# Product keys on one Trainium2 core: the order of selection, joins and matrix products within a round

## The chip, the cores and the metric

The kernel runs on 1 core of one Trainium2 chip, as one program. The metric is the device time of one execution in microseconds (us). A core has five engines that each work through a queue of their own, in order: TensorE (PE, matrix products; its weight loads are shown as PEld), VectorE (DVE), ScalarE (ACT), GpSimdE (POOL) and SyncE (SP). They wait for one another by semaphores.

## The reference, cut to what matters

The reference is a stack of eight layers on x of shape 8 x 256 x 128 (2048 tokens of 128 numbers), each added to x after a layer norm. Layers 6 and 8 are product-key layers, and they are what the change touches. Cut to its core, with b * n = 256 tokens at a time in the kernel:

```
# h = 8 heads, nk = 32 keys per half, k = 8 picked, ne = 1024 experts
xn  = batch norm of inputs (over all tokens)
q   = (xn @ w_q.T) -> 2 halves x 8 heads x 128
sim = einsum('pbnhd,hkpd->pbnhk', q, keys)          # 2 x 8 x 32 scores per token
s, i = top_k(sim, 8)                                # best 8 of 32, in each half
all_scores = sx[..., :, None] + sy[..., None, :]    # 64 sums
all_idx    = ix[..., :, None] * nk + iy[..., None, :]
scores, pk = top_k(all_scores, 8)                   # best 8 sums, and their experts
idx = take_along_axis(all_idx, pk)
o   = gelu(inputs . key_in[idx]) * softmax(scores)
out = sum over heads and picks of o * key_out[idx]
```

## The kernel before

The program is a row of stages. Each of the stages keeps x transposed in SBUF (`k.xT`) and ends with a barrier of all engines. `product_keys` is a stage that stands twice, as the fifth and the seventh of those listed in `STAGES`. It begins with the layer norm and the batch norm, and then works in eight rounds (`PAIRS`), each for a pair of 128 tokens, 256 tokens in all. The engines' queues are written out by hand; the order of the calls in each engine's block is the order in which it issues them.

A round p has these parts. PE computes the scores (`sim`, with the keys and `w_q` multiplied beforehand into `k.M`), and ACT copies them out of PSUM (`sims_out`). DVE looks for the best 8 of 32 in each half (`top_keys`, then `top_numbers` for the indices, one call for each 128 tokens). POOL forms 20 candidate sums (`sums`) and the numbers that go with them (`keys`), DVE finds the best 8 sums (`top_sums`), ACT copies the positions (`positions`), and DVE turns positions into expert numbers (`pick`, `experts`), which ACT splits into a high part (of 16) and a low part (of 64) (`split_out`). PE transposes the parts and the shares (`turn`), ACT copies them (`turned_parts_out`), and DVE makes low-order shares (`low_part`), rows by high part (`share_rows`) and one-hots by low part (`one_hot`, in two halves of 64 tokens, a = 0 and 1). PE multiplies one with the other (`outer`, 256 small products in four quarters, in two PSUM buffers), ACT copies the high-order part of a quarter (`high_out_of`), and DVE adds the low-order part (`join`): this is W, the weight of every expert for every token. Apart from that, PE computes all 1024 inner products with `key_in` (`activations`, four groups t = 0 to 3 in two PSUM banks) and ACT applies Gelu to them into G (`gelus`). POOL multiplies W by G (`weigh`, two halves), PE multiplies the result by `key_out` and adds x (`out`), and ACT writes the new x (`new_x`).

PE's banks A0 and A0 + 1 are used by `sim` and `activations` in turn; the semaphores `a_mm` and `a_used` count these uses, and `sim_use(p)` and `gelu_use(p)` say which use is whose. `last(p, n)` is true in the last n rounds. In the kernel before, DVE, ACT, POOL and PE run the selection two rounds ahead: while round p's outer products run, DVE looks for the keys of round p + 2. Two rounds of selection therefore stand ahead of the loop.

Of the kernel before, what the change touches and what calls it, by code (L numbers as in the profile page):

```python
# [1631 lines left out]
def product_keys(nc, k):  # L1632
# [5 lines left out]
    with ctx:  # L1638
# [18 lines left out]
        rows = sb("rows", [128, 2, HI, 128], F16)  # L1657
        high_part_of = sb("high_part_of", [128, 2, HI, QW])
        onehot = sb("onehot", [128, 2, LOW, OW], F16)
        G, WG = sb("G", [128, HI, 128]), sb("WG", [128, HI, 128])  # L1660
        A0, TB, O0, XB = 0, 2, 3, 7
        bn, bn_rstd, low_made, numbers_made, eps_set = sem("bn"), sem("bn_rstd"), sem("low_made"), sem("numbers_made"), sem("eps_set")
        xn_ready, a_mm, a_used, tops_ready, topi_ready = sem("xn_ready"), sem("a_mm"), sem("a_used"), sem("tops_ready"), sem("topi_ready")
# [8 lines left out]
        def wait(e, s, v):  # L1672
            if v > 0:
                e.wait_ge(s, v)

        def last(p, n=1):

            return p + n >= PAIRS

        def sim_use(p):  # L1680

            return 2 * p if p < 2 else 6 * p - 8

        def gelu_use(p):

            return 6 * p + 6 - (4 if last(p) else 2 if last(p, 2) else 0)

        def pair(p):

# [2 lines left out]
        with nc.Block() as block:  # L1692
            @block.tensor
            def _(e):
# [11 lines left out]
                def activations(p):  # L1706

                    for t in range(4):
                        wait(e, a_used, gelu_use(p) + t - 1)
                        for j in range(4):  # L1710
                            for r in range(2):
                                mm = e.matmul(k.bank[A0 + t % 2][r * LOW:(r + 1) * LOW, j * 128:(j + 1) * 128],  # L1712
                                              k.key_inT[:, (4 * t + j) * LOW:(4 * t + j + 1) * LOW],
                                              k.zT[:, p * PW + r * 128:p * PW + (r + 1) * 128], start=True, stop=True)
                        mm.then_inc(a_mm, 1)
# [42 lines left out]
                e.wait_ge(ln.z_ready, NC)  # L1758
                sim(0)
                sim(1)  # L1760
                sim(2)
                turn(0)
                activations(0)
                for p in range(PAIRS):
                    outer(p, 0)
                    outer(p, 1)
                    if not last(p):
                        turn(p + 1)
                    if not last(p, 3):
                        sim(p + 3)  # L1770
                    if not last(p):
                        activations(p + 1)
                    out(p)

            @block.scalar
            def _(e):
# [24 lines left out]
                        wait(e, a_mm, sim_use(p) + t + 1)  # L1801
                        e.activation(sims[:, t, :], k.bank[A0 + t][:, :], ACT.Copy).then_inc(a_used, 1)  # L1802

                def gelus(p):
                    wait(e, wg_ready, 2 * p)
                    for t in range(4):
                        wait(e, a_mm, gelu_use(p) + t + 1)
                        e.activation(G[:, 4 * t:4 * t + 4, :], k.bank[A0 + t % 2].rearrange("p (a n) -> p a n", a=4),
                                     ACT.Gelu).then_inc(a_used, 1)

                def numbers(p):
# [44 lines left out]
                normalise(2)  # L1856
                positions(0)
                exponentials(0)
                split_out(0)
                turned_parts_out(0)  # L1860
                numbers(1)
                sims_out(2)
                normalise(3)
                gelus(0)
                positions(1)
                for p in range(PAIRS):
                    if not last(p):
                        exponentials(p + 1)
                    high_out_of(p, 0, 0)
                    high_out_of(p, 0, 1)  # L1870
                    if not last(p):
                        split_out(p + 1)
                    high_out_of(p, 1, 0)
                    high_out_of(p, 1, 1)
                    if not last(p):
                        turned_parts_out(p + 1)
                    if not last(p, 2):
                        numbers(p + 2)
                    if not last(p, 3):
                        sims_out(p + 3)  # L1880
                    if not last(p, 4):
                        normalise(p + 4)
                    if not last(p):
                        gelus(p + 1)
                    if not last(p, 2):
                        positions(p + 2)
                    new_x(p)

            @block.gpsimd
            def _(e):  # L1890
                e.memset(bn_eps[:, :], BN_EPS).then_inc(eps_set, 1)
                e.wait_ge(eps_set, 1)
                e.tensor_copy(number[:, :, :], along(k.iota_f[:, 0:CAND], 128)).then_inc(numbers_made, 1)
                e.wait_ge(numbers_made, 1)

                def runs(x, y, out):

                    at = 0
                    for (x0, x1), (y0, y1) in RUNS:
                        nx, ny = x1 - x0, y1 - y0  # L1900
                        i = e.tensor_tensor(out(at, nx, ny), x[:, :, x0:x1].unsqueeze(3).broadcast_to([128, 2 * PH, nx, ny]),
                                            y[:, :, y0:y1].unsqueeze(2).broadcast_to([128, 2 * PH, nx, ny]), ALU.add)
                        at += nx * ny
                    return i

                def sums(p):
                    wait(e, tops_ready, p + 1)
                    wait(e, pos_ready, p)
                    runs(tops[:, 0, :, :], tops[:, 1, :, :],
                         lambda at, nx, ny: cand[:, :, at:at + nx * ny].rearrange("p h (a b) -> p h a b", a=nx)).then_inc(cand_ready, 1)  # L1910

                def keys(p):

                    wait(e, topf_ready, 2 * p + 2)
                    wait(e, picked, p)
                    runs(topf[:, 0, :, :], topf[:, 1, :, :],
                         lambda at, nx, ny: cand_key[:, at:at + nx * ny, :].rearrange("p (a b) h -> p h a b", a=nx)).then_inc(cand_key_ready, 1)

                def weigh(p, a):

                    half = slice(a * OW, (a + 1) * OW)
                    if a == 0:
                        wait(e, a_used, gelu_use(p) + 4)
                        if not last(p):
                            wait(e, share_ready, p + 2)
                    wait(e, joined, QUARTERS * p + 2 * a + 2)
                    e.tensor_tensor(WG[:, :, half], WG[:, :, half], G[:, :, half], ALU.mult).then_inc(wg_ready, 1)  # L1927

                sums(0)
                keys(0)  # L1930
                sums(1)
                keys(1)
                for p in range(PAIRS):
                    weigh(p, 0)
                    if not last(p, 2):
                        sums(p + 2)
                    weigh(p, 1)
                    if not last(p, 2):
                        keys(p + 2)

            @block.vector
            def _(e):
# [114 lines left out]

                    return WG[:, :, a * OW:(a + 1) * OW]

                def join(p, a):  # L2060

                    if a == 0:
                        wait(e, out_mm, p)
                    for q in range(2):
                        n = QUARTERS * p + 2 * a + q
                        wait(e, high_out, n + 1)
                        e.tensor_tensor(weights(a)[:, :, q * QW:(q + 1) * QW],  # L2067
                                        k.psum[:, O0 + 2 * q:O0 + 2 * q + 2, :].rearrange("p b (n s j) -> p s j (b n)", s=2, j=HI)[:, 1],
                                        high_part_of[:, q, :, :], ALU.add).then_inc(joined, 1)

                top_keys(0)
                top_numbers(0, 0)
# [1 line left out]
                top_sums(0)  # L2074
                e.wait_ge(low_made, 1)
                e.wait_ge(numbers_made, 1)
                top_keys(1)
                pick(0)
                experts(0)
                top_numbers(1, 0)  # L2080
                top_numbers(1, 1)
                low_part(0)
                top_sums(1)
                for p in range(PAIRS):
                    share_rows(p)
                    one_hot(p, 0)
                    one_hot(p, 1)
                    if not last(p):
                        pick(p + 1)
                    join(p, 0)  # L2090
                    if not last(p):
                        experts(p + 1)
                    if not last(p, 2):
                        top_keys(p + 2)
                        top_numbers(p + 2, 0)
                    join(p, 1)
                    if not last(p, 2):
# [78 lines left out]
```

## Time and profile before

| | us |
|---|---|
| median of 3 runs | 1392.2 |
| lowest and highest | 1390.47, 1394.51 |
| the profiled execution | 1394.6 |
| its span, from the first to the last instruction | 1392.5 |
| PE busy | 1098.5 |
| DVE busy | 1075.0 |
| ACT busy | 632.6 |
| POOL busy | 531.2 |

The busy times are sums over the whole program of one profiled execution. The mean granted clock of TensorE was 0.803 of full speed. The share of an engine's busy time is an average over stages that have different limits, so it says little on the two stages of the change; the views by stage and by instruction say more. In a timeline, an instruction's row may carry, in brackets, the idle time of its engine ahead of it and what ended that.

### The profile page before, as it was taken

The page shows a single profiled execution, that of the slowest core. Times are in us where ns is not written, and L with a number is a line of the kernel's source. Part 1 is how long each engine was busy: PE and PEld are TensorE (multiplying, and loading weights), DVE is VectorE, ACT ScalarE, POOL GpSimd, SP SyncE. Part 2 cuts the span into 40 slices and gives each one's busy share as a digit, 9 for nine tenths or more (in the row PEclk, how much of TensorE's full clock was granted, in tenths as well). Part 3 has the DMA queues.
Part 4 walks back from the last instruction along what each step waited for, and adds up shares of the span by engine and source line. Part 5 has one row for each costly group of instructions (what it writes and reads, how often), then busy time and mean ns, then how long its engine had stood idle before and what let it go on. Part 6 is the DMA issues. An engine that isn't in the chain of part 4 may idle for free. (4 is left out here: it accounts for less than half of the span.)

```text
span 1392.5 us, 25937 instructions
## 1 busy us (share of the span) xinstructions
PE 1098.5 (79%) x8921; PEld 740.7 (53%) x8921; DVE 1075.0 (77%) x3603; ACT 632.6 (45%) x1048; POOL 531.2 (38%) x459
## 2 busy tenths in 40 slices
PE   6579985788887997454999998866666459998897
PEld 2337762233335773113888888812222148887897
DVE  4649986767528995959989997269999598999981
ACT  4357764144565775343333333165554433333330
POOL 2238984000024993312222222129998122222211
PEclk9789995599998998766677667678999756667777
DMA  7000006222000000000000000000000000000001
GB/s 192 1 0 1 0 1 145 39 47 43 8 0 1 1 0 0 0 0 1 2 2 3 2 2 2 1 0 1 0 0 0 1 1 2 2 2 2 2 2 31
DMA packets 29362, 18.89 MB, mean 14 GB/s; under 512 B 2859, under 2 KB 28220, under 8 KB 29244
## 3 DMA queue, kind: packets, MB, share of 16 engines
q1 hardware_dynamic: 26072, 14.74, 5.2%
q10 hardware_dynamic: 3172, 2.62, 0.6%
q8 instruction: 68, 1.11, 0.3%
q14 instruction: 50, 0.41, 0.1%
HBM read 12.96 MB, written 4.19 MB: 12 GB/s over the span
## 5 line engine op out<-in xcount | busy, mean ns | idle before, releaser
L1739 PE MATMUL psum<-rows,onehot 64*64 64x32 f16 x4096 | 261.5, 296 | 4.8 <-DVE onehot L2053 4.8
L1739 PEld LDWEIGHTS psum<-rows,onehot 64*64 64x64 f16 x4096 | 259.6, 219 | 6.9 <-DVE onehot L2053 5.3
L1927 POOL TENSOR_TENSOR WG<-WG,G 128x1024 f32<-128x1024 f32 x32 | 75.5, 2360 | 361.8 <-DVE share L2033 274.5
L600 POOL TENSOR_TENSOR hl<-h,hcut 128x512 fp32r<-128x512 f32 x128 | 183.6, 1469 | 46.8 <-DVE hcut L130 46.8
L1433 POOL TENSOR_TENSOR Bu<-Bs,dtu 128x512 f32<-128x512 f32 x64 | 133.5, 2113 | 6.9 <-ACT Bs L1542 5.8
L1845 ACT ACTIVATE high_part_of<-psum 128x512 f32<-128x512 f32 x64 | 38.3, 599 | 178.7 <-PE psum L1739 178.7
L1712 PE MATMUL psum<-zT,key_inT 128*64 128x128 f32 x1024 | 79.5, 322 | 42.0 <-ACT sims L1802 25.7
L992 ACT ACTIVATE P<-psum 128x1024 f32<-128x1024 f32 x64 | 65.6, 1024 | 100.7 <-PE psum L1039 100.7
L130 DVE TENSOR_SCALAR hcut<-h 128x512 uint32<-128x512 uint32 x128 | 110.0, 900 | 0.0
L1712 PEld LDWEIGHTS psum<-zT,key_inT 128*64 128x64 f32 x1024 | 71.3, 166 | 61.4 <-ACT sims L1802 39.8
L680 ACT ACTIVATE h<-psum,smallT 128x512 f32<-128x512 f32 x128 | 85.2, 688 | 38.6 <-PE psum L138 38.6
L1144 DVE TENSOR_REDUCE m<-psum 128x2 f32<-128x512 f32 x128 | 81.2, 684 | 24.2 <-PE psum L1018 21.9
L1598 DVE TENSOR_TENSOR_SCAN h<-Ab,Bu 128x512 f32<-128x512 f32 x64 | 95.2, 1488 | 2.8 <-POOL Bu L1433 2.2
L2067 DVE TENSOR_TENSOR WG<-psum,high_part_of 128x512 f32<-128x512 f32 x64 | 42.9, 686 | 62.5 <-ACT high_part_of L1845 62.0
L778 DVE TENSOR_TENSOR h<-psum,h 128x512 f32<-128x512 f32 x128 | 81.9, 680 | 1.4 <-PE psum L628 1.4
L1979 DVE FIND_INDEX8 topi<-tops,sims 128x8 uint32<-128x32 f32 x512 | 83.0, 185 | 0.0
L688 ACT ACTIVATE hh<-hcut 128x512 fp32r<-128x512 f32 x128 | 73.8, 623 | 14.7 <-DVE hcut L130 14.7
L1703 PE MATMUL psum<-M,xn 128*128 128x512 f32 x64 | 55.9, 1025 | 28.8 <-ACT xn L1788 26.2
L1018 PE MATMUL psum<-slots 48*128 48x256 bf16 x256 | 53.4, 323 | 27.6 <-DVE m L1144 18.9
L1054 PE MATMUL psum<-P,Vh 128*32 128x256 f32 x512 | 71.6, 402 | 3.9 <-ACT P L992 2.9
L2053 DVE TENSOR_TENSOR onehot<-low_no,lowT 128x4096 f16<-128x4096 f16 x32 | 71.8, 2284 | 0.0
L1754 PE MATMUL psum<-WG,key_out 64*128 64x128 f32 x1024 | 66.7, 290 | 5.4 <-POOL WG L1927 5.4
(295 smaller groups left out, 2291.7 us busy)
## 6 DMA issues: line engine op xcount, KB each, us to landing
slots<-attention_parts SPq DMA_DIRECT2D x32, 96.0 KB
attention_parts<-parts ACTq DMA_DIRECT2D x18, 128.0 KB, 4.1
slots<-attention_parts SPq DMA_DIRECT2D x32, 64.0 KB
xin<-in_L_attn_a_x_dram SPq DMA_DIRECT2D x4, 256.0 KB, 4.3
w<-in_L_ffn_w_dram SPq DMA_DIRECT2D x1, 1024.0 KB, 5.7
key_out<-in_L_ffn_key_out_dram SPq DMA_DIRECT2D x2, 512.0 KB
slots<-attention_parts SPq DMA_DIRECT2D x32, 32.0 KB
out_dram<-xout SPq DMA_DIRECT2D x4, 256.0 KB, 2.9
```

The costliest lines, as they stand in the source:

```text
L130: return e.tensor_scalar(dst.bitcast(U32), src.bitcast(U32), CUT, CUT, ALU.logical_shift_right, ALU.logical_shift_left)
L600: e.tensor_tensor(hl[:, x % 4, s, :], h[:, x % 4, s, :], hcut[:, x % 4, s, :], ALU.subtract).then_inc(low_ready, 1)
L680: e.activation(h[:, x % 4, s, :], k.bank[j % 4][:, :], ACT.Relu, bias=k.b1[:, j:j + 1]).then_inc(h_ready, 1)
L688: e.activation(hh[:, x % 4, s, :], hcut[:, x % 4, s, :], ACT.Copy).then_inc(hh_ready, 1)
L778: e.tensor_tensor(h[:, x % 4, s, :], k.bank[W0 + x % 2][:, :], h[:, x % 4, s, :], ALU.mult).then_inc(hw_ready, 1)
L1144: e.tensor_reduce(m[:, g // 8, h:h + 2], k.bank[g % 2].rearrange("p (a t) -> p a t", a=2), AX.X, ALU.max)\
L1433: e.tensor_tensor(Bu[:, c, :], Bs[:, c, :], dtu[:, chunk(c)], ALU.mult).then_inc(bu_ready, 1)
L1598: e.tensor_tensor_scan(h[:, c, :], Ab[:, c, :], Bu[:, c, :], 0.0, ALU.mult, ALU.add).then_inc(h_ready, 1)
L1712: mm = e.matmul(k.bank[A0 + t % 2][r * LOW:(r + 1) * LOW, j * 128:(j + 1) * 128], k.key_inT[:, (4 * t + j) * LOW:(4 * t + j + 1) * LOW], k ...
L1739: mm = e.matmul(k.psum[half, O0 + n // 16, (n % 16) * 2 * HI:(n % 16 + 1) * 2 * HI], onehot[half, a, :, n], rows[half, :, :, a * OW + n], ...
L1927: e.tensor_tensor(WG[:, :, half], WG[:, :, half], G[:, :, half], ALU.mult).then_inc(wg_ready, 1)
L1979: i = e.max_index(topi[:, w, t * PH + h, :], tops[:, w, t * PH + h, :], sims[:, t, g:g + NK])
```

## The change

In the two product-key stages, every engine's queue gets another order. The instructions themselves are the same, except that G has two buffers.

- DVE: `top_numbers` and `top_sums` of round p + 1 (in place of p + 2) stand between the joins of round p, the four joins are called one by one (a quarter each), `pick` and `experts` of p + 1 stand ahead of the last join, and `top_keys(p + 2)` behind it.
- ACT: `numbers`, `positions` and `exponentials` of round p + 1 stand between the copies of round p's quarters; then follow `sims_out(p + 2)`, `normalise(p + 3)`, `split_out(p + 1)`, two Gelus, the copies of the transposed parts and two more Gelus.
- PE: behind the outer products come `sim(p + 2)` in place of `turn(p + 1)` and `sim(p + 3)`, then two groups of `activations`, `turn(p + 1)`, the other two groups, and `out(p)`.
- POOL: `sums(p + 1)` waits for the second one-hot of round p and stands ahead of the first `weigh`; `keys(p + 1)` stands between the two, and it is the second `weigh`, in place of the first, that waits for the shares of p + 1.
- Ahead of the loop stands one round of selection, and `top_keys(1)`.

```diff
-        G, WG = sb("G", [128, HI, 128]), sb("WG", [128, HI, 128])
+        G, WG = sb("G", [128, 2, HI, 128]), sb("WG", [128, HI, 128])
...
-            return 2 * p if p < 2 else 6 * p - 8
+            return 2 * p if p < 2 else 6 * p - 4
...
-            return 6 * p + 6 - (4 if last(p) else 2 if last(p, 2) else 0)
+            return 6 * p + 4 - (2 if last(p) else 0)
...
-                sim(2)
+                activations(0, range(4))
                 turn(0)
-                activations(0)
                 for p in range(PAIRS):
                     outer(p, 0)
                     outer(p, 1)
+                    if not last(p, 2):
+                        sim(p + 2)
                     if not last(p):
+                        activations(p + 1, (0, 1))
                         turn(p + 1)
-                    if not last(p, 3):
-                        sim(p + 3)
-                    if not last(p):
-                        activations(p + 1)
+                        activations(p + 1, (2, 3))
                     out(p)
...
-                def gelus(p):
-                    wait(e, wg_ready, 2 * p)
-                    for t in range(4):
+                def gelus(p, groups):
+                    wait(e, wg_ready, 2 * (p - 1))
+                    for t in groups:
...
                 positions(0)
                 exponentials(0)
+                gelus(0, range(4))
                 split_out(0)
                 turned_parts_out(0)
-                numbers(1)
-                sims_out(2)
-                normalise(3)
-                gelus(0)
-                positions(1)
                 for p in range(PAIRS):
-                    if not last(p):
-                        exponentials(p + 1)
                     high_out_of(p, 0, 0)
                     high_out_of(p, 0, 1)
                     if not last(p):
+                        numbers(p + 1)
+                    high_out_of(p, 1, 0)
+                    if not last(p):
+                        positions(p + 1)
+                        exponentials(p + 1)
+                    high_out_of(p, 1, 1)
+                    if not last(p, 2):
+                        sims_out(p + 2)
+                    if not last(p, 3):
+                        normalise(p + 3)
+                    if not last(p):
                         split_out(p + 1)
-                    high_out_of(p, 1, 0)
-                    high_out_of(p, 1, 1)
-                    if not last(p):
+                        gelus(p + 1, (0, 1))
                         turned_parts_out(p + 1)
-                    if not last(p, 2):
-                        numbers(p + 2)
-                    if not last(p, 3):
-                        sims_out(p + 3)
-                    if not last(p, 4):
-                        normalise(p + 4)
-                    if not last(p):
-                        gelus(p + 1)
-                    if not last(p, 2):
-                        positions(p + 2)
+                        gelus(p + 1, (2, 3))
                     new_x(p)
...
                     if a == 0:
                         wait(e, a_used, gelu_use(p) + 4)
-                        if not last(p):
-                            wait(e, share_ready, p + 2)
+                    elif not last(p):
+                        wait(e, share_ready, p + 2)
...
                 sums(0)
                 keys(0)
-                sums(1)
-                keys(1)
                 for p in range(PAIRS):
+                    if not last(p):
+                        wait(e, oh_ready, 2 * p + 2)
+                        sums(p + 1)
                     weigh(p, 0)
-                    if not last(p, 2):
-                        sums(p + 2)
+                    if not last(p):
+                        keys(p + 1)
                     weigh(p, 1)
-                    if not last(p, 2):
-                        keys(p + 2)
...
-                top_keys(1)
                 pick(0)
                 experts(0)
-                top_numbers(1, 0)
-                top_numbers(1, 1)
+                top_keys(1)
                 low_part(0)
-                top_sums(1)
                 for p in range(PAIRS):
                     share_rows(p)
                     one_hot(p, 0)
                     one_hot(p, 1)
                     if not last(p):
+                        top_numbers(p + 1, 0)
+                    join(p, 0, 0)
+                    if not last(p):
+                        top_numbers(p + 1, 1)
+                    join(p, 0, 1)
+                    if not last(p):
+                        top_sums(p + 1)
+                    join(p, 1, 0)
+                    if not last(p):
                         pick(p + 1)
-                    join(p, 0)
-                    if not last(p):
                         experts(p + 1)
+                    join(p, 1, 1)
                     if not last(p, 2):
                         top_keys(p + 2)
-                        top_numbers(p + 2, 0)
-                    join(p, 1)
-                    if not last(p, 2):
-                        top_numbers(p + 2, 1)
                     if not last(p):
                         low_part(p + 1)
-                    if not last(p, 2):
-                        top_sums(p + 2)
```

## Rows read from the trace of the kernel before

**Rows 1.** Busy time by stage: first search, rounds 0-5, round 6; rounds 0-5 again.

```profile
core 0: us, PE busy (x) PEld busy (x) DVE busy (x) ACT busy (x) POOL busy (x), PEclk, DMA share, GB/s
...
620.60:658.10 37.50, 14.29 (x77) 8.67 (x76) 36.58 (x307) 14.71 (x24) 8.88 (x16) 0.63 0.00 1
658.10:846.80 188.70, 173.52 (x2366) 156.55 (x2366) 173.97 (x997) 66.40 (x132) 45.37 (x60) 0.71 0.01 2
846.80:874.30 27.50, 26.69 (x395) 25.63 (x393) 20.26 (x22) 9.03 (x17) 4.72 (x2) 0.69 0.01 2
...
1142.50:1330.50 188.00, 172.78 (x2367) 156.12 (x2367) 173.66 (x997) 66.51 (x132) 45.39 (x60) 0.71 0.01 2
```

**Rows 2.** Timeline, DVE, round 3 to 4: start, us, line, out<-in, count, idle before.

```profile
749.43 4.49 DVE L2053 TENSOR_TENSOR onehot<-low_no,lowT 128x4096 f16<-128x4096 f16 x2
...
753.83 1.48 DVE L2004 TENSOR_TENSOR hit<-number,posf 128x2560 f16<-128x2560 f16 x1
...
758.85 0.69 DVE L2067 TENSOR_TENSOR WG<-psum,high_part_of 128x512 f32<-128x512 f32 x1
...
761.17 0.69 DVE L2067 TENSOR_TENSOR WG<-psum,high_part_of 128x512 f32<-128x512 f32 x1 [1.63 <-ACT high_part_of L1845]
761.78 0.39 DVE L2021 TENSOR_TENSOR expert_i<-hit 128x128 uint32<-128x128 f16 x1
...
763.29 3.08 DVE L1967 MAX8 tops<-sims 128x8 f32<-128x32 f32 x32
...
769.14 1.27 DVE L2067 TENSOR_TENSOR WG<-psum,high_part_of 128x512 f32<-128x512 f32 x2
...
772.91 0.27 DVE L2039 TENSOR_TENSOR shareT<-psum,shareT 128x128 f16<-128x128 f32 x1
773.10 1.38 DVE L1988 MAX8 best<-cand 128x8 f32<-128x20 f32 x16
...
777.23 1.22 DVE L2044 TENSOR_TENSOR at_high<-number,highT 128x2048 f16<-128x2048 f16 x1
...
780.69 4.49 DVE L2053 TENSOR_TENSOR onehot<-low_no,lowT 128x4096 f16<-128x4096 f16 x2
```

**Rows 3.** Timeline, PE: rounds 2 to 4, and the last round's out.

```profile
742.80 1.97 PE L1712 MATMUL psum<-zT,key_inT 128*64 128x128 f32 x32 [1.85 <-ACT sims L1802]
...
748.47 3.84 PE L1754 MATMUL psum<-WG,key_out 64*128 64x128 f32 x64
...
752.24 16.35 PE L1739 MATMUL psum<-rows,onehot 64*64 64x32 f16 x256
...
769.22 3.62 PE L1703 MATMUL psum<-M,xn 128*128 128x512 f32 x4
...
774.07 3.68 PE L1712 MATMUL psum<-zT,key_inT 128*64 128x128 f32 x32 [1.24 <-ACT sims L1802]
...
894.42 6.79 PE L1754 MATMUL psum<-WG,key_out 64*128 64x128 f32 x64 [2.68 <-POOL WG L1927]
```

**Rows 4.** Timeline, ACT, rounds 2 and 3.

```profile
743.99 1.28 ACT L1808 ACT_TABLE_LOAD   x1 [0.26 <-PE psum L1712]
...
745.28 1.09 ACT L1808 ACTIVATE G<-psum 128x512 f32<-128x512 f32 x2
...
760.54 0.60 ACT L1845 ACTIVATE high_part_of<-psum 128x512 f32<-128x512 f32 x1 [3.43 <-PE psum L1739]
...
773.02 0.31 ACT L1814 ACTIVATE topf<-topi 128x128 f16<-128x128 uint32 x1 [2.95 <-DVE topi L1979]
```

**Rows 5.** Timeline, ACT, ahead of the first round: the positions.

```profile
633.04 0.75 ACT L1820 ACTIVATE posf<-pos 128x128 f16<-128x128 uint32 x1 [1.94 <-DVE pos L1994]
```

**Rows 6.** Timeline, POOL's keys (round 3); POOL's weigh and DVE's at_high (round 6).

```profile
773.61 1.56 POOL L1901 TENSOR_TENSOR cand_key<-topf 128x128 f16<-128x128 f16 x4 [0.78 <-ACT topf L1815]
...
864.61 2.35 POOL L1927 TENSOR_TENSOR WG<-WG,G 128x1024 f32<-128x1024 f32 x1 [4.16 <-DVE WG L2067]
...
864.89 3.15 DVE L2044 TENSOR_TENSOR at_high<-number,highT 128x2048 f16<-128x2048 f16 x1
```

**Rows 7.** Busy time by stage: after the last outer products (columns as Rows 1).

```profile
890.50:901.70 11.20, 8.03 (x70) 7.52 (x68) 0.69 (x1) 1.04 (x3) 2.34 (x1) 0.55 0.00 1
```

More of the change, by code:

```diff
@@ L1704, in sim, with activations @@
                                  start=True, stop=True).then_inc(a_mm, 1)
-                def activations(p):
-                    for t in range(4):
+                def activations(p, groups):
+                    for t in groups:
                         wait(e, a_used, gelu_use(p) + t - 1)
@@ L1802, in sims_out @@
                         e.activation(sims[:, t, :], k.bank[A0 + t][:, :], ACT.Copy).then_inc(a_used, 1)
-                def gelus(p):
-                    wait(e, wg_ready, 2 * p)
-                    for t in range(4):
+                def gelus(p, groups):
+                    wait(e, wg_ready, 2 * (p - 1))
+                    for t in groups:
                         wait(e, a_mm, gelu_use(p) + t + 1)
-                        e.activation(G[:, 4 * t:4 * t + 4, :], k.bank[A0 + t % 2].rearrange("p (a n) -> p a n", a=4),
+                        e.activation(G[:, p % 2, 4 * t:4 * t + 4, :], k.bank[A0 + t % 2].rearrange("p (a n) -> p a n", a=4),
                                      ACT.Gelu).then_inc(a_used, 1)
@@ L1923, in weigh @@
                         wait(e, a_used, gelu_use(p) + 4)
-                        if not last(p):
-                            wait(e, share_ready, p + 2)
+                    elif not last(p):
+                        wait(e, share_ready, p + 2)
                     wait(e, joined, QUARTERS * p + 2 * a + 2)
-                    e.tensor_tensor(WG[:, :, half], WG[:, :, half], G[:, :, half], ALU.mult).then_inc(wg_ready, 1)
+                    e.tensor_tensor(WG[:, :, half], WG[:, :, half], G[:, p % 2, :, half], ALU.mult).then_inc(wg_ready, 1)
                 sums(0)
                 keys(0)
-                sums(1)
-                keys(1)
                 for p in range(PAIRS):
+                    if not last(p):
+                        wait(e, oh_ready, 2 * p + 2)
+                        sums(p + 1)
                     weigh(p, 0)
-                    if not last(p, 2):
-                        sums(p + 2)
+                    if not last(p):
+                        keys(p + 1)
                     weigh(p, 1)
-                    if not last(p, 2):
-                        keys(p + 2)
             @block.vector
@@ L2058, in weights, with join @@
                     return WG[:, :, a * OW:(a + 1) * OW]
-                def join(p, a):
-                    if a == 0:
+                def join(p, a, q):
+                    if a == 0 and q == 0:
                         wait(e, out_mm, p)
[L2064 to L2069, printed above, removed]
+                    wait(e, high_out, QUARTERS * p + 2 * a + q + 1)
+                    e.tensor_tensor(weights(a)[:, :, q * QW:(q + 1) * QW],
+                                    k.psum[:, O0 + 2 * q:O0 + 2 * q + 2, :].rearrange("p b (n s j) -> p s j (b n)", s=2, j=HI)[:, 1],
+                                    high_part_of[:, q, :, :], ALU.add).then_inc(joined, 1)
                 top_keys(0)
```

## The prediction

> **What bounds the kernel now.** I first read the busy shares by stage [rows 1]. The stage in question stands twice in the program. In each copy the rounds 0 to 5 take 188.7 and 188.0 us, 31.4 us a round, with DVE busy for 174 us of them and PE for 173. Neither engine is far from full, so the question is which queue closes the loop from one round to the next.
>
> That is answered by DVE's timeline over one round [rows 2]. The start of the one-hots moves from 749.43 to 780.69, a period of 31.26, and DVE is idle in it only for the 1.63 us ahead of the second join; the rest, start to start, is 29.6. So DVE's queue is the loop, and its only slack is the wait for the matrix products. PE's timeline [rows 3] is the second reading: after the outer products (16.35 us, then the transposes and 3.62 us of `sim`) PE waits for ACT's copy of `sims` (1.24 us at 774.07). Ahead of that copy ACT had itself waited 2.95 us for DVE's second `top_numbers` (773.02) [rows 4]. Then come two halves of `activations`, and `out` last (748.47, 3.84 us). `out` ends at 752.31 and the next outer products begin at 752.24, although DVE's first one-hot was ready at about 751.6. So PE's own chain ends half a microsecond after DVE's and both close the round together.
>
> The work before the first outer product is DVE alone: 36.6 of 37.5 us busy [rows 1]. DVE runs two rounds of selection there, while PE has little to do. At the other end DVE has next to nothing left: round 6 takes 27.5 us.
>
> **The change part by part.** No instruction is added to DVE's, PE's, ACT's or POOL's total, and no DMA is issued in this stage. Everything is order, so the sum has three terms per copy of the stage: the lead-in, the six full rounds, and round 6.
>
> *Lead-in.* Both `top_numbers(1)` halves and `top_sums(1)` leave it. From [rows 2], a half takes 2.58 (769.14 to 772.91 less two joins of 0.6), `top_sums` 4.13 (773.10 to 777.23): 2 x 2.58 + 4.13 = 9.29. `top_keys(1)` stays but goes behind `pick(0)`, so it no longer hides ACT's copy of the positions, 0.75 us [rows 5], which starts as the search ends. Net -8.55 us. The Gelu of pair 0, moved ahead of `split_out(0)`, runs while DVE is in `pick`, and I cost it at nothing; without that cover it would cost up to 1.28 + 2 x 1.09 a copy [rows 4]. Twice: **-17.1**.
>
> *A full round.* Let 0 be the start of `one_hot(p,1)`. PE starts `outer` at about 0.1 (estimate: the join follows its copy's end by 0.03 [rows 2, 4]). A quarter's copy starts 8.30 after the products' start for the second quarter (760.54 against 752.24) and the quarters are 4.03 to 4.1 apart; a join can start 0.63 after that. So joins may start at 5.0, 9.0, 13.1 and 17.1. DVE, with the pieces of [rows 2]:
> one-hot to 2.2; `top_numbers` half to 4.8; wait to 5.0, join to 5.6; half to 8.2; wait to 9.0, join to 9.6; `top_sums` to 13.8; join to 14.4; `pick` 5.02 (753.83 to 758.85) to 19.4; `experts` 1.51 to 20.9; last join to 21.5; `top_keys` 3.1 to 24.6; `low_part` 0.19 to 24.8; `share_rows` 3.46 to 28.3; first one-hot of the next round 2.2 to 30.5. The waits sum to 1.1 instead of 1.63, and one wait of DVE for itself (0.17) goes.
>
> Now what DVE waits for. `pick` needs the positions: searched at 13.6, copied by 14.4, a tie. ACT's exponential follows with its table load and ends near 16.0; the copy of the last quarter, queued behind it, is due at 16.5. `numbers(p+1)`, now ahead of the third quarter's copy, finds its indices at 8.2. POOL's `sums` has a new wait for the one-hots (2.3) with `weigh(p,0)` and `keys` queued behind; `weigh` can't start before 9.7 anyway, takes 2.35 and `keys` 1.56 [rows 6], so the keys are there at 13.7, before `pick`. The second `weigh` now waits for `share` and the last join, starts at 21.6 under `top_keys`, and ends near 24.0.
>
> The chain that ties with DVE is ACT's. PE's `outer` ends at E = 16.45; `sim` directly behind it ends at E+3.6; second copy of `sims` 0.6, `normalise` and `split_out` about 0.5 each (estimates from the 0.60 of a copy twice as wide), table load 1.28, two Gelus 1.09, the three transposed parts 0.6 (estimate, three small copies that overlap) [rows 4]: E+8.2 = 24.6, exactly when DVE comes to `low_part`. PE must have transposed them by E+7.6, behind two of the four `activations` groups. These two take 1.97 at the full clock (742.80) and 3.68 at half (774.07) [rows 3]. They now start at E+3.6 in place of about E+5.5, straight behind `sim`, which runs at half rate; so I take 2.7 between the ends. Then the transposes (0.9, estimate) end at E+7.2 and the tie stands; at 3.68 they end at E+8.2 and the parts come 0.9 late (0.2 of PE's and ACT's handovers included). Below nothing can be gained, since DVE is at `low_part` no sooner. Of the ten full rounds with a `sim`, two are slow now (3.68 here, 3.34 in the other copy); I take 0.2 a round, so a period of **30.7**.
>
> The rest of PE's queue: the other two groups wait for Gelus and end at E+9.0, and `out` (0.7 and 3.84) ends at E+13.5 = 30.0, 0.6 before PE is needed. So PE leaves the loop, just. The second buffer of G lets Gelus start before `weigh` is done; here they would hardly have waited. Six rounds: 6 x 30.7 = 184.2 in place of 188.7 and 188.0: **-8.3**.
>
> *Round 6* now does the selection of round 7, apart from `top_keys`. DVE is done with the last join at 21.5 and waits for the transposed parts: without `sim`, ACT starts at the split (E+4.3), +1.28 +1.09 +0.6 = E+7.3, 23.8; then 0.19 + 3.46 + 2.2 give 29.6, and I add 0.3 for a collision with POOL below: 29.9 against 27.5, in both copies: **+4.8**. Round 7 is unchanged.
>
> Sum: -17.1 - 8.3 + 4.8 = -20.6. The profiled execution took 1394.6 us (span 1392.5); 1374.0 on that basis. The median of the runs is 1392.2, 2.4 lower, which gives 1371.6; I say **1372**.
>
> **A lock between DVE and POOL.** A row shows the danger: at_high takes 1.22 us [rows 2] but 3.15 at 864.89 [rows 6], when `weigh` had just begun on POOL. So an overlap costs DVE 1.93 us. The order of the change keeps them apart in full rounds by the 3.1 us of `top_keys`, against 2.35 of `weigh`; in round 6, where `top_keys` is missing, DVE's wait for ACT does it, nearly. The Trainium skill (SBUF — State Buffer, section "SBUF: two separate sides") says that the two engines share one pair of ports under an exclusive lock, held for a whole instruction, which a DVE operation with two SBUF inputs also takes; the 3.15 us row agrees. By that page POOL's `keys`, which now end at 13.7, would also hold up the subtraction that ends `top_sums` at 13.6, by at most one of their four adds. By the row alone I count nothing for it; by the page it is up to 0.4 us a round and 1377 instead of 1372.
>
> **The rivals.**
> *The transposed parts come late* (0.14) in every round. ACT now puts a table load and two Gelus ahead of them, PE two groups of products. For: the tie; against: the products have run at the full clock in eight of ten such rounds. At 0.9 a round, of which 0.2 is in the forecast, 12 x 0.7 = 8 us less gain: 1380.
> *The round stays as long as it is* (0.10), that is, the reordering does not free PE's chain, because sims, Gelus and `out` still follow one another behind the outer products: only the lead-in and round 6 count, -17.1 + 4.8 = -12.3, from 1392.2: 1380.
> *The collision in every round* (0.06): `weigh`, late by 0.8 or more, meets at_high as it did at 864.89, 12 x 1.93 = 23: 1395, no change. Its mild form, one of the `keys` adds (1.56 / 4) against the subtraction, is 12 x 0.4 = 5: 1377, inside the forecast's own range. Against the strong form: both engines leave the last join together, and `top_keys` is longer than `weigh`.
> *Slower: `out` at the slow clock* (0.10). The granted clock averages 0.71 over the full rounds [rows 1], between its levels of 1.2 and 2.4 GHz. In the stretch after the last outer products it was 0.55 [rows 7], near the lower level, and `out` took 6.79 (894.42) after them and a pause, instead of 3.84 [rows 3]. Now `out` comes some 2 us sooner after the outer products. At 6.79, from E+9.7 on, it ends at E+16.5, 2.3 us past the next need at E+14.2: in the 14 rounds of both copies that have a successor, 14 x 2.3 = 32: 1404. It decides from the point where `out` takes over 4.5 us; at 6.0 in every round the gain is gone, and from 6.3 on the kernel is slower by over 4 us. Against: in the steady round `sim` and `activations` lie between with hardly a pause, as they do now.
> *More than forecast* (0.05): DVE at its bare 29.5 (12 x 1.2 = 14) and round 6 as short as now (4.8): 1353 at the least, and 1363 at half of that.
>
> **How the numbers follow.** My forecast holds 0.55, its own range 1366 to 1378. A measurement of this kernel tells about 0.3% (4 us) from no change. Faster: 0.55 + 0.14 + 0.10 + 0.05 = 0.84; same: 0.06; slower: 0.10. The range runs from 1363 to 1386: it takes in the late parts and the unchanged round, and leaves out the collision, the slow clock and most of the last case, 0.19.
>
> **What would show it.** Right: the first outer products about 28.9 us after the first search instead of 37.5; period 30.5 to 30.9; DVE waits ahead of the first two joins and little elsewhere; the last round but one near 29.9. Wrong: a wait of DVE near 0.9 ahead of `low_part` in most full rounds (late parts); at_high at 3 us in most rounds (lock); `out` over 4.5 us with PE's next outer products right behind it (clock); or a period still of 31.3.

## The result, and the profile after

The changed kernel takes 1371.4 us (median of 4 runs, 1370.18 to 1373.56) against 1392.18 before: a ratio of 0.985, with an interval of 0.983 to 0.987. The forecast was 1372. The profiled span went from 1392.5 to 1371.8 us.

Busy time by stage, of the changed kernel, with the columns of [rows 1]: the lead-in, rounds 0 to 5, round 6, round 7.

```profile
621.05:650.00 28.95, 9.45 (x73) 6.00 (x71) 27.45 (x194) 10.78 (x17) 2.82 (x8) 0.68 0.00 1
650.00:833.50 183.50, 171.08 (x2370) 152.01 (x2370) 174.19 (x997) 69.37 (x137) 45.32 (x60) 0.72 0.01 2
833.50:864.10 30.60, 28.33 (x391) 27.17 (x391) 27.07 (x135) 9.63 (x18) 7.56 (x10) 0.67 0.01 2
864.10:891.00 26.90, 22.84 (x326) 22.26 (x324) 4.20 (x5) 3.28 (x8) 4.70 (x2) 0.62 0.01 2
```

The lead-in is 8.5 us shorter than in [rows 1], and DVE's busy time in it fell from 36.58 to 27.45. In rounds 0 to 5 DVE has the same 174.2 us of work (173.97 before), in 183.5 us instead of 188.7. What was saved there is idle time.

The whole difference, read from the starts of the outer products in PE's timeline of both kernels (us, both copies of the stage):

| | before | after | difference | forecast |
|---|---|---|---|---|
| first search to first outer product | 37.45, 37.43 | 28.94, 28.93 | -17.0 | -17.1 |
| rounds 0 to 5 | 188.75, 188.02 | 183.52, 183.84 | -9.4 | -8.3 |
| round 6 | 27.42, 27.43 | 30.63, 30.65 | +6.4 | +4.8 |
| round 7, and all between and around the copies | | | -0.7 | 0 |
| span | 1392.5 | 1371.8 | -20.7 | -20.6 |

One round of the changed kernel, timeline of DVE, ACT and PE (columns as [rows 2]); 739.43 is the start of the one-hots of round 3, and 770.01 that of the next round.

```profile
739.43 4.49 DVE L2045 TENSOR_TENSOR onehot<-low_no,lowT 128x4096 f16<-128x4096 f16 x2
741.77 16.34 PE L1739 MATMUL psum<-rows,onehot 64*64 64x32 f16 x256 [1.12 <-DVE onehot L2045]
746.75 0.69 DVE L2057 TENSOR_TENSOR WG<-psum,high_part_of 128x512 f32<-128x512 f32 x1 [0.24 <-ACT high_part_of L1844]
750.71 0.69 DVE L2057 TENSOR_TENSOR WG<-psum,high_part_of 128x512 f32<-128x512 f32 x1 [0.68 <-ACT high_part_of L1844]
...
758.05 3.49 PE L1703 MATMUL psum<-M,xn 128*128 128x512 f32 x4
761.47 1.97 PE L1712 MATMUL psum<-zT,key_inT 128*64 128x128 f32 x32
762.78 0.68 DVE L2057 TENSOR_TENSOR WG<-psum,high_part_of 128x512 f32<-128x512 f32 x1
762.98 1.28 ACT L1807 ACT_TABLE_LOAD   x1
763.61 2.36 POOL L1920 TENSOR_TENSOR WG<-WG,G 128x1024 f32<-128x1024 f32 x1 [8.14 <-DVE WG L2057]
764.28 1.08 ACT L1807 ACTIVATE G<-psum 128x512 f32<-128x512 f32 x2
...
765.56 0.31 ACT L1837 ACTIVATE lowT<-psum 128x128 f16<-128x128 f32 x1
766.36 0.27 DVE L2031 TENSOR_TENSOR shareT<-psum,shareT 128x128 f16<-128x128 f32 x1
766.55 1.22 DVE L2036 TENSOR_TENSOR at_high<-number,highT 128x2048 f16<-128x2048 f16 x1
767.47 3.84 PE L1754 MATMUL psum<-WG,key_out 64*128 64x128 f32 x64
770.01 4.49 DVE L2045 TENSOR_TENSOR onehot<-low_no,lowT 128x4096 f16<-128x4096 f16 x2
772.35 2.85 PE L1739 MATMUL psum<-rows,onehot 64*64 64x32 f16 x42 [1.05 <-DVE onehot L2045]
```

Three things are to be seen. The period is 30.58. DVE waits for another engine ahead of the first two joins only, 0.24 and 0.68 us. And the outer products now wait for DVE (1.12, then 1.05), while `out` (767.47, 3.84) is done at 771.3: PE has left the loop, which the rows of before, with `out` ending at the next outer products' start, did not have [rows 3]. ACT's copy of the last transposed part ends at 765.87, and DVE comes to `low_part` at 766.36.

Round 6, and `out` of round 7, of the changed kernel:

```profile
855.36 2.36 POOL L1920 TENSOR_TENSOR WG<-WG,G 128x1024 f32<-128x1024 f32 x1 [8.14 <-DVE WG L2057]
...
857.19 0.29 DVE L2031 TENSOR_TENSOR shareT<-psum,shareT 128x128 f16<-128x128 f32 x1 [1.98 <-ACT lowT L1837]
857.40 1.40 DVE L2036 TENSOR_TENSOR at_high<-number,highT 128x2048 f16<-128x2048 f16 x1
860.37 3.84 PE L1754 MATMUL psum<-WG,key_out 64*128 64x128 f32 x64
861.04 4.49 DVE L2045 TENSOR_TENSOR onehot<-low_no,lowT 128x4096 f16<-128x4096 f16 x2
...
884.32 5.30 PE L1754 MATMUL psum<-WG,key_out 64*128 64x128 f32 x64 [2.68 <-POOL WG L1920]
```

DVE's first one-hot of round 7 is there at 863.2, but `out` ends at 864.2 and the outer products start at 864.14: in this one round PE still closes. (PE's ends are modelled, so a matrix product can seem to start a little before the one ahead of it is done.)

### The profile page after: what moved, and what is told of

Read it like the earlier page. It is cut to its first block and busy times, and to the rows that moved or that the text cites. A ratio compares the mean times of both kernels' runs of the same rounds, so it can differ in the third digit from the quotient of the medians.

```text
span 1371.8 us, 25973 instructions
## 1 busy us (share of the span) xinstructions
PE 1088.8 (79%) x8921; PEld 730.9 (53%) x8921; DVE 1072.5 (78%) x3603; ACT 631.6 (46%) x1048; POOL 524.5 (38%) x459
## 5 line engine op out<-in xcount | busy, mean ns | idle before, releaser
L1712 PE MATMUL psum<-zT,key_inT 128*64 128x128 f32 x1024 | 73.5, 305 | 29.0 <-ACT G L1807 16.4
L1712 PEld LDWEIGHTS psum<-zT,key_inT 128*64 128x64 f32 x1024 | 65.1, 155 | 50.3 <-ACT sims L1801 29.7
L1894 POOL TENSOR_TENSOR cand<-tops 128x128 f32<-128x128 f32 (+1 forms) x64 | 20.3, 348 | 186.0 <-DVE onehot L2045 144.3
```

## The experiments

My theory: before, DVE's and PE's queues closed the round together, with PE the tighter; the new order takes PE out, DVE alone sets the period, and the rest is the shorter lead-in. The rivals: PE still sets the round; or the second buffer of G, which I had costed at nothing, does the work.

**PE's share, in both kernels.** The last group of `activations` is computed twice, in the changed kernel and, with the same edit, in the kernel before. The output stays the same.

```diff
-                        for j in range(4):
+                        for j in [*range(4), *range(4 if t == 3 else 0)]:
```

In the changed kernel:

> The changed kernel with the last group of activations (16 products, 0.98 us at the full clock) computed twice a round on PE. If PE has left the loop, its idle time of 1.05 to 1.18 us ahead of the outer products takes it: 0 in full rounds, 1 to 2 in round 6, where PE is the later one: 1373 to 1375. Rival, PE still closes the round: 14 x 0.98 = +14, 1385.

In the kernel before:

> The kernel before with the same group computed twice. By the prediction's reading PE's chain ends half a microsecond after DVE's there, so nothing hides it: 7 rounds x 2 x 0.98 = +14, 1406 us. Rival, DVE alone closed the round before too: 1392 to 1396.

Measured: 1374.5 us in the changed kernel (1374.42 to 1375.75; ratio to before 0.987, 0.986 to 0.989), 3.1 more than without; and 1408.9 in the kernel before (1408.17 to 1410.85; 1.012, 1.010 to 1.014), 15.7 more than the 1393.16 of the kernel before beside it. The starts of the outer products say where. In the kernel before, an undisturbed round grows from 31.26 to 32.13, by the whole length of the added group (2.84 for 1.97), and the 14 rounds ahead of the last ones grow by 15.9 together (in four of them the first groups of products took 3.1 to 3.4 for 1.97, without the addition in two); the lead-in stays as it was, at 37.44. In the changed kernel the twelve full rounds together grow by 0.2 us, and 2.5 of the 3.1 us fall in the two rounds 6, where PE was late already. The waits of PE on DVE's one-hots, in the first copy (columns: total us, times, longest), first the changed kernel, then this one:

```profile
PE psum L1739 <- DVE onehot L2045: 14.9, 7, 8.2
```

```profile
PE psum L1739 <- DVE onehot L2045: 7.8, 1, 7.8
```

Of seven waits only that of the lead-in is left (in the second copy, 0.06 to 0.33 us of each): the added products have eaten PE's 1.0 to 1.2 us of slack in each round, and cost little else. PE's margin in the changed kernel is thus about as long as one group, 1 us.

**DVE's share, in both kernels.** `at_high`, 1.22 us, is computed a second time into a spare tile; in both kernels the output stays the same.

```diff
                     wait(e, rows_ready, p)
+                    e.tensor_tensor(spare[:, :, :], number[:, 0:HI, :], across(highT[:, :], HI), ALU.is_equal)
```

In the changed kernel:

> The changed kernel with at_high (1.22 us on DVE) made once more a round, into a spare tile. If DVE's queue alone closes the round: 1.23 us in the lead-in and in six rounds, 0.4 in round 6, where PE is 0.8 late already, twice: +18, 1389 us. Rival, PE's or ACT's chain closes the round as in the kernel before: only the lead-in and little more, 1374 to 1378.

In the kernel before:

> The kernel before with at_high made once more a round into a spare tile (1.23 us of DVE). With PE ending 0.55 later than DVE in a round, DVE's extra work first uses that up: 0.68 in six rounds, 1.23 in the lead-in, nothing in round 6, twice: +11, 1403 us. Rival, DVE's queue alone closed the round before as it does after: 7 x 1.23 x 2 = +17, 1409.

Measured: 1389.5 us in the changed kernel (1386.01 to 1391.24; 0.997, 0.996 to 0.999), 18.1 more; 1400.3 in the kernel before (1399.52 to 1401.84; 1.005, 1.003 to 1.007), 5.9 more than the 1394.42 beside it. Whole times are a rough measure of so little: the work ahead of the first search, which no edit touches, took 616.2 to 621.8 us in the ten profiled executions. So I go by the stretch from the first search to the last outer products, in both copies. The 16 additions are worth 16 x 1.22 = 19.5 us: this stretch grows by 16.9 in the changed kernel and by 10.1 in the kernel before. The row of the latter, PE's waits on the one-hots in the first copy (the longest, 3.7, is that of the lead-in):

```profile
PE psum L1740 <- DVE onehot L2055: 6.1, 5, 3.7
```

Its period in the undisturbed rounds went from 31.26 to 31.91, by the 0.65 that is left of 1.22 once DVE's slack is used up (I had expected 0.68), and PE waits 0.59 for the one-hots. The period of the changed kernel went from 30.58 to 31.71, by 1.13. Where PE had been the later one anyway, in the rounds of the kernel before that took 31.6 to 32.2, the added work cost less. So its full rounds give 6.7 us in place of the 8.2 expected, the lead-ins 2.3, and round 6, where I had put nothing, 1.1. The expected 11 is thus about right where the edit acts. The span of the profiled execution grew by 5.7 only; the missing 4.4 us lie outside of this stretch, and no run shows why. The four runs together settle the first point: before, PE set the round by half a microsecond; now DVE does, by 1 us.

**One buffer of G in the new order.** The Gelus of round p + 1 then wait for both halves of `weigh` of round p.

```diff
-        G, WG = sb("G", [128, 2, HI, 128]), sb("WG", [128, HI, 128])
+        G, WG = sb("G", [128, HI, 128]), sb("WG", [128, HI, 128])
...
-                    wait(e, wg_ready, 2 * (p - 1))
+                    wait(e, wg_ready, 2 * p)
...
```

> The changed kernel with one buffer of G, so that the Gelus of round p+1 wait for the second weigh of round p. By the prediction's sentence that the Gelus would hardly have waited: 1371 to 1375 us. Rival: the second buffer is what carries the change. The second weigh ends 7.85 us after the outer products (763.61 + 2.36 against 758.12 in the changed kernel), and the table load, two Gelus and the transposed parts follow in ACT's queue: 1.28 + 1.08 + 0.6, so low_part can start 10.9 after the outer products in place of 8.24. That is 2.7 us a full round and some 3.5 in round 6: 12 x 2.7 + 2 x 3.5 = 39, or 1411 us, and DVE waits for ACT's lowT in all rounds.

Measured: 1394.5 us (1388.17 to 1398.49, 10 runs; ratio 1.0005, 0.998 to 1.002). The whole gain is gone, so my expectation failed; the rival's 1411 was too high as well. Timeline of this kernel, ACT, POOL and DVE, at the end of a round:

```profile
703.72 1.28 ACT L1807 ACT_TABLE_LOAD   x1
704.40 2.35 POOL L1920 TENSOR_TENSOR WG<-WG,G 128x1024 f32<-128x1024 f32 x1 [8.15 <-DVE WG L2057]
706.78 1.09 ACT L1807 ACTIVATE G<-psum 128x512 f32<-128x512 f32 x2 [1.78 <-POOL WG L1920]
...
708.41 0.29 DVE L2031 TENSOR_TENSOR shareT<-psum,shareT 128x128 f16<-128x128 f32 x1 [1.17 <-ACT lowT L1837]
```

The second `weigh` ends at 706.75, and only then do the Gelus begin, with the transposed parts behind them; DVE waits 1.17 us at `low_part`. Its one-hots start at 680.22 and 712.07, a period of 31.85 instead of 30.58. Its waits over the first copy:

```profile
DVE shareT L2031 <- ACT lowT L1837: 11.2, 7, 4.1
```

The changed kernel has one such wait, of 2.0 us, in round 6. From the first one-hot to the last, this kernel takes 226.0 and 225.5 us in the two copies, the changed one 215.5 and 215.8: that is 20.2 of the 20.8 us between the spans (1392.6 and 1371.8). The lead-in keeps its 28.94 us; the loss is in the full rounds (16.1 us) and in round 6 (5.2), and it happens to be as large as the whole gain. The rival had the table load start after the wait; it runs during the `weigh`, 1.28 us sooner than reckoned.

The opposite, a second buffer of G in the old order, was not run. The trace of the kernel before says that it had nothing to shorten there: all waits of ACT ahead of its Gelus (total us, times) end on PE, none on POOL.

```profile
  PE psum L1712: 28.7, 46
```

So the buffer is worth nothing without the order, by the trace alone, and the order nothing without the buffer, by this run.

**POOL's sums without their wait for the one-hots.** The wait keeps them away from DVE's float16 products; without it they start as soon as `top_keys` is done.

```diff
-                        wait(e, oh_ready, 2 * p + 2)
                         sums(p + 1)
```

> The changed kernel without POOL's wait for the second one-hot, so that its four candidate sums of a round run as soon as the top keys are there, against DVE's at_high, rows and one-hots. By the lead-in of the kernel before, where they ran against pick (POOL took 4.51 in place of 1.27, pick 5.18 in place of 5.02), DVE loses 0.16 a round: +2, 1373 us. Rival, each of the four holds DVE up for its own 0.3: 12 x 1.2 = +14, 1385.

Measured: 1377.1 us (1375.02 to 1377.58; 0.988, 0.985 to 0.990), between the two. From the first one-hot to the last it takes 2.3 us more in either copy than the changed kernel, 0.33 a round. Timeline, POOL and DVE:

```profile
674.02 8.50 POOL L1894 TENSOR_TENSOR cand<-tops 128x128 f32<-128x128 f32 x4 [0.56 <-DVE tops L1958]
...
675.30 2.40 DVE L2039 TENSOR_TENSOR rows<-at_high,shareT 128x4096 f16<-128x4096 f16 x1
677.62 4.73 DVE L2044 TENSOR_TENSOR onehot<-low_no,lowT 128x4096 f16<-128x4096 f16 x2
...
704.84 4.29 POOL L1894 TENSOR_TENSOR cand<-tops 128x128 f32<-128x128 f32 x4 [0.56 <-DVE tops L1958]
...
705.26 1.37 DVE L2035 TENSOR_TENSOR at_high<-number,highT 128x2048 f16<-128x2048 f16 x1
...
708.88 4.61 DVE L2044 TENSOR_TENSOR onehot<-low_no,lowT 128x4096 f16<-128x4096 f16 x2
```

POOL's four adds, 1.27 us in the changed kernel, stretch to 8.5 in nine of the 14 rounds, as at 674.02, and to 4.3 or 6.4 in the others: an add comes to its end about when a product of DVE does. DVE loses about 0.12 us in each product that meets one (`rows` 2.40 for 2.29, two one-hots 4.73 for 4.49), mostly in three products a round, and that makes the 0.33. Both sums missed this: the one had put 0.16 a round, the rival 1.2. So the wait of `sums` is worth having, a few us, but it carries little of the gain.

**Another order inside the round.** If DVE alone sets the period, its own idle 0.9 us can be had: both halves of `top_numbers` go ahead of the first join, and `top_sums` is cut at its two searches. So that nothing else becomes late, POOL's `keys` go ahead of both `weigh`, and ACT copies the transposed parts after one Gelu instead of two, and does `normalise` last.

```diff
                     if not last(p):
                         top_numbers(p + 1, 0)
+                        top_numbers(p + 1, 1)
                     join(p, 0, 0)
                     if not last(p):
-                        top_numbers(p + 1, 1)
+                        best_sums(p + 1)
                     join(p, 0, 1)
                     if not last(p):
-                        top_sums(p + 1)
+                        places(p + 1)
                     join(p, 1, 0)
                     if not last(p):
+                        less_best(p + 1)
                         pick(p + 1)
...
-                        gelus(p + 1, (0, 1))
+                        gelus(p + 1, (0,))
                         turned_parts_out(p + 1)
-                        gelus(p + 1, (2, 3))
+                        gelus(p + 1, (1, 2, 3))
...
```

> The changed kernel with another order in the full rounds: both searches for numbers ahead of the first join, the maxima of the sums ahead of the second, the subtraction behind the third; keys ahead of the first weigh; one Gelu ahead of the transposed parts, normalise behind the Gelus. If DVE's waits ahead of the first two joins (0.24 and 0.68) are what is left in the round, they go and 0.7 comes back ahead of the third join, and a wait of DVE for itself (0.17) goes: period 30.0 in place of 30.58, 12 x 0.55 = -7, 1365 us. Rivals: ACT's chain to low_part or PE's out closes the round at the old period, 1371; PE stands for the first join, 0.1 to 0.5 a round worse, 1373 to 1378.

Measured: 1365.1 us (1364.87 to 1365.25; ratio to before 0.980, 0.977 to 0.982), the time that was expected, but in part by luck. The period is 29.95 to 29.97 in five of the twelve full rounds, 30.13 and 30.20 in two, and 30.42 to 30.50 in five, so the full rounds together give 4.9 us and not 7; round 6, where I had put nothing, gives 1.2. One of the long rounds, PE and DVE:

```profile
757.73 2.92 PE L1712 MATMUL psum<-zT,key_inT 128*64 128x128 f32 x32
...
762.23 0.29 DVE L2039 TENSOR_TENSOR shareT<-psum,shareT 128x128 f16<-128x128 f32 x1 [0.43 <-ACT lowT L1837]
```

Here the first two groups of `activations` took 2.92 us at a granted clock of 0.66, and the transposed parts came 0.43 late; where they took 1.97, at 1.00 (818.26), DVE had no wait there and the round took 29.95. So the rival, ACT's chain to `low_part`, closes five rounds of this order, by the clock of these products.

**The same, and the ends of the stage.** In addition `top_keys(1)` goes ahead of `pick(0)`, where it should hide ACT's copy of the positions; in round 6 two Gelus go ahead of `split_out`; and in round 7 DVE, which has nothing else to do, takes the second `weigh` off POOL, a quarter behind each join.

```diff
+                top_keys(1)
                 pick(0)
                 experts(0)
-                top_keys(1)
...
                     join(p, 1, 0)
+                    if last(p):
+                        weigh_quarter(p, 0)
...
```

> As the run before, and also top_keys(1) ahead of pick(0) (hides the 0.8 wait for positions, -0.8 a copy), in round 6 two Gelus ahead of the split (PE's out sooner, -0.8 a copy; DVE gains nothing, as at_high then meets weigh), and in round 7 the second weigh on DVE in two quarters in place of 2.34 on POOL (-1.7 a copy): -6.6 against the run before, 1358 us. Rival: what is saved in rounds 6 and 7 returns as PE at the lower clock in out, 1361 to 1363.

Measured: 1359.0 us (1358.6 to 1364.13; ratio to before 0.976, 0.973 to 0.979). Timeline of DVE in the lead-in, in a full round and in round 7:

```profile
640.07 0.29 DVE L2043 TENSOR_TENSOR shareT<-psum,shareT 128x128 f16<-128x128 f32 x1 [1.70 <-ACT lowT L1837]
...
764.64 4.49 DVE L2057 TENSOR_TENSOR onehot<-low_no,lowT 128x4096 f16<-128x4096 f16 x2
...
774.20 0.68 DVE L2069 TENSOR_TENSOR WG<-psum,high_part_of 128x512 f32<-128x512 f32 x1
774.79 1.39 DVE L1988 MAX8 best<-cand 128x8 f32<-128x20 f32 x16
776.08 0.68 DVE L2069 TENSOR_TENSOR WG<-psum,high_part_of 128x512 f32<-128x512 f32 x1
...
794.60 4.49 DVE L2057 TENSOR_TENSOR onehot<-low_no,lowT 128x4096 f16<-128x4096 f16 x2
...
873.54 0.69 DVE L2069 TENSOR_TENSOR WG<-psum,high_part_of 128x512 f32<-128x512 f32 x1 [2.55 <-ACT high_part_of L1844]
874.33 0.69 DVE L2077 TENSOR_TENSOR WG<-WG,G 128x512 f32<-128x512 f32 x1
```

The first two joins have no wait, and the period is 29.96 in this round. Behind the last join the weighing of a quarter takes 0.69 us on DVE; POOL's half takes 2.3. The sum of 6.6 nearly came out (6.1 by the medians), but one of its terms had the wrong sign: the lead-in got longer, 29.85 and 29.84 us for 28.93. The wait for the positions is gone, but `top_keys(1)` no longer covers the split and the transposed parts, for which DVE now waits 1.70 at `low_part`. What made up for it is round 7, 1.5 and 2.6 us shorter to the end of `out`, and the rounds ahead of it, 1.7 us together; some 2 us lie outside of the rounds. The old place of `top_keys(1)` with the rest of this version was not run. This version is 2.4% (33 us) faster than the kernel before by its ratio, and by the two ratios 0.9% faster than the change.

## Why the prediction came out right, point by point

**Lead-in.** Foreseen 28.9, measured 28.94 and 28.93. The Gelu of pair 0 was hidden behind `pick`, as costed.

**Full rounds.** Foreseen 30.7 with a chain of 30.5; measured 30.58. The 0.2 added for rounds with slow products was not needed. I had put 2.7 between the ends of `sim` and of the first two groups of `activations`; it was 1.9, as these took 1.97 (761.47, granted clock 1.00) in eleven of the twelve full rounds, and in the one where they took 3.03 the round was still 30.58. The tie at `low_part` became half a microsecond of slack (765.87 against 766.36) for another reason: ACT's chain, which ends there, took 7.76 us from the end of the outer products and not the 8.2 of my estimates (`sim` 3.43 for 3.6, the copy, `normalise` and `split_out` 1.4 for 1.6). The unneeded 0.2 is the difference of the rounds, -9.4 for -8.3. DVE's waits ahead of the joins, 0.24 + 0.68 = 0.92, were put nearly right (1.1).

**PE leaves the loop "just".** It left by 1.0 to 1.2 us in the first copy (0.75 to 1.18 in the second) in place of 0.6, mostly since `out`, behind the Gelus of this shorter chain, ended 0.3 sooner; the added products of the experiment show the margin.

**Round 6.** DVE's part was right: its one-hots start 29.87 us apart (831.17 and 861.04), for 29.9 foreseen. But the round took 30.6, since I closed it with DVE's chain alone. PE's second half of `activations` took 3.27 there and `out` came at 860.37, 0.8 us too late. This step is mis-sized by +1.6 over both copies. The run without POOL's wait shows that it is the time of these products: in its first copy they took 1.97 and round 6 took 29.86, in its second 3.68 and 31.27.

**Round 7 and the rest.** I put nothing; they gave 0.7 back, the sum of `out` at other clocks (5.30 for 6.79 in the first copy, 6.69 for 5.64 in the second) and of smaller things that I didn't resolve. The errors of the terms, +0.1, -1.1, +1.6 and -0.7, add up to -0.1. Each term is right to 1.6 us; that the sum is right to 0.1 is luck.

**What was wrong.** "The second buffer of G lets Gelus start before `weigh` is done; here they would hardly have waited." With one buffer the gain is nil, 23 us. My own working held the contradiction: it had the second `weigh` end near 24.0, and two Gelus (1.09) and the copies (0.6) due by 24.6, which means a start of the Gelus at 22.9. The wait it left out is 24.0 - 22.9 = 1.1 us a round, and the run measured 1.17. I had judged the buffer by the old order, in whose trace the second `weigh` ends at 772.83 and the Gelus begin at 777.43 only, and not by the new times. This was luck too: the forecast survived because the buffer is in the change.

**The rivals.** Late transposed parts: none in full rounds; the one wait at `low_part` in the first copy is that of round 6 (1.98), which was foreseen. The unchanged round: 30.58, refuted. `out` at the slow clock: 3.84 in all rounds that have a successor, so the rival's 6.79 did not come. The collision: `at_high` 1.22 in full rounds and 1.40 in round 6, where it overlapped the last 0.3 us of `weigh` (855.36 to 857.72), against the 3.15 of [rows 6] when `weigh` had just begun. The mild form, by the Trainium skill (SBUF — State Buffer, section "SBUF: two separate sides"), where a DVE operation with two SBUF inputs waits for POOL's whole instruction, did not show. POOL's `keys`, four adds that took 1.60 from 753.87 on, overlapped the subtraction:

```profile
753.87 1.60 POOL L1894 TENSOR_TENSOR cand_key<-topf 128x128 f16<-128x128 f16 x4
...
755.26 0.28 DVE L1989 TENSOR_TENSOR shifted<-best 128x128 f32<-128x128 f32 x1
```

It took 0.28, and none of the 16 in the program took more, though 13 of them began, like this one, before the records of the adds end. Here the measurement decides against the 0.4 of that page's rule, for short adds (the times of POOL's records are rough, and the overlap is 0.2 us); the 3.15 stands for a long multiply.

## What to carry to other kernels

When two queues close a loop together, a new order can take one of them out of it, but the sum must then be closed with both queues in every round, the last ones too. A buffer is costed at the times of the new order: ask when its reader frees it and when its next writer is due. Adding a known piece of work to one engine in both kernels, as done here, tells which engine sets the loop, and by how much, more surely than its busy share does. Read the answer from the period of the rounds and not from the whole time alone, and check a forecast term by term: a right sum can hide two wrong terms, as in the last two runs.

## What the runs showed of the hardware

- An activation's table load (1.28 us) ran ahead of the activation's wait for POOL: with one buffer of G it stands at 703.72, while the Gelu behind it waited until 706.78. It didn't run ahead of the wait for PE: at 743.99 it had itself waited 0.26 for PE's products [rows 4].
- `at_high`, a float16 product on DVE, lost nearly all that was left of a POOL multiply of 2.35 us under which it began: 1.93 where 2.07 was left [rows 6], 0.66 of 0.79 (the other order), 0.57 of 0.71 (the same with the ends), 0.18 of 0.32 (the changed kernel). By these rows it waited for the multiply's end.
- Small adds of POOL beside a row of float16 products of DVE were the ones that suffered: four took 4.3 to 8.5 us in place of 1.27, while DVE lost about 0.12 us in each product that met one. Why an add costs a product so little was not tried.
